# PV four steps behind the scores, a prologue whose two halves overlap, and products of zeros ahead of the first transposes

### Which function is being tuned?

```python
h = layernorm(x)
q, k, v = heads(h @ Wq), heads(h @ Wk), heads(h @ Wv)      # 16 heads x 1024 x 128
local = abs(i - j) < 32
glob = (i < 16) | (j < 16)
s = q @ k.T * 128 ** -0.5 + where(local | glob, 0, -inf)
x = x + unheads(softmax(s) @ v) @ Wo
def ternary(w):
    return clip(round(w / max(mean(abs(w)), 1e-8)), -1, 1)
g = gelu(layernorm(x) @ ternary(w1).T + b1)                # 1024 x 1024, exact gelu
out = x + g @ ternary(w2).T + b2
```

### What was edited?

- PV is four steps behind (`LAG = 4`, before 3). The copies of a head's first half (`outcopy(.., 0)`) move from step 7 of its phase to step 0 of the next, and POOL's `outputs` and `globalnorm` move with them. One more `attend` stands behind the last phase.
- In the prologue DVE takes the statistics and the scales of rows 512 to 1023 between the steps of the first half's scales, before the first transposes. ACT takes its second square root and its load of the Exp table before the first weights.
- The first K and Q block are computed in one function, `firstkeys`, by parts: first the high-by-high products of both blocks, then those with the weights' low parts, then those with the low part of x.
- PE runs 29 products of zeros (128x512 each) from the moment that `ph` is cleared, one more between `lay(0)` and `spread(0)`, and five after the first two transposes. Their results are read by nobody.
- In the last phase `ternary_transposes` move from steps 6 and 7 to behind `output(2, ..)`, all four together, and their copies on ACT behind `lasthigh`. `thresholds(0)` moves one phase earlier.

The diff, without the old helpers of DVE's prologue:

```diff
@@ -291,7 +291,7 @@
 
             return 16 * (p * 2 + a)
 
-        LAG = 3
+        LAG = 4
 
         def var(t):
             return 0 if t == 0 else 2 if t == ST - 1 else 1
@@ -475,12 +475,13 @@
                 nc.gpsimd.tensor_tensor(o[:, 1, :], of[:, quad, lo:512], o[:, 0, :], ALU.subtract).then_inc(s_olo, 1)
 
             def phase(p, a, work):
+                if a == 1:
+                    globalnorm(p)
+                if not (p is 0 and a == 0):
+                    outputs(p - 1 + a, 1 - a, 0)
+                work()
                 if not (p is 0 and a == 0):
                     outputs(p - 1 + a, 1 - a, 1)
-                work()
-                if a == 0:
-                    globalnorm(p)
-                outputs(p, a, 0)
 
             firstvalues()
             split(1, 1, None)
@@ -498,11 +499,13 @@
                 pair(p)
             nc.gpsimd.memset(halfs[:, :], 0.5).then_inc(s_mask, 1)
             phase(LAST - 1, 0, lambda: nexthead(NH - 2, 0, blk(LAST - 1, 0, 0)))
+            globalnorm(LAST - 1)
             rowscales(NH - 1, 1)
 
             pool.wait_ge(s_womx, NPAIR)
             pool.wait_ge(s_inv, 5 * NH)
             nc.gpsimd.tensor_tensor(woz[:, :], wom[:, :], invv[:, :], ALU.mult).then_inc(s_womx, 1)
+            outputs(LAST - 1, 0, 0)
             split(NH - 1, 1, blk(LAST - 1, 1, 0))
             outputs(LAST - 1, 0, 1)
             pool.wait_ge(s_womx, NPAIR + 4)
@@ -612,8 +615,8 @@
                                              accum_out=grs[:, :]).then_inc(s_ge, 1)
                     if s + 2 < ST or follows:
                         exp(*((p, a, s + 2) if s + 2 < ST else (p + a, 1 - a, s + 2 - ST)))
-                    if s == 4 + LAG and follows:
-                        outcopy(p, a, 0)
+                    if s == 0 and not (p is 0 and a == 0):
+                        outcopy(p - 1 + a, 1 - a, 0)
                     if s == LAG and not (p is 0 and a == 0):
                         outcopy(p - 1 + a, 1 - a, 1)
             def ternarycopy(i):
@@ -637,6 +640,9 @@
             for m in range(3):
                 act.dma_start(wst[:, 0, m, :, :], w_v[m][:, :, 0:DH]).then_inc(s_w[0], 16)
             root(1, slice(0, ST // 2))
+            root(7, slice(ST // 2, ST))
+            act.wait_ge(s_z, 1)
+            nc.scalar.activation(sd[:, 0:1], ph[:, 0, 0, 0:1], ACT.Exp).then_inc(s_warm, 1)
             act.wait_ge(s_inv, 5)
             for m in (MK, MQ):
                 nc.scalar.activation(wsp[:, 0, 0, m, :, :].rearrange("p c n -> p (c n)"),
@@ -644,11 +650,7 @@
                                      scale=rw[:, 0, m:m + 1]).then_inc(s_whi, 1)
             for i in range(2):
                 xthi(i, i, 0)
-            root(7, slice(ST // 2, ST))
-
             blockhi(0, 0, FIRST[0], 0)
-            act.wait_ge(s_z, 1)
-            nc.scalar.activation(sd[:, 0:1], ph[:, 0, 0, 0:1], ACT.Exp).then_inc(s_warm, 1)
             blockhi(1, 1, FIRST[1], 0)
             for i in range(2, 4):
                 act.wait_ge(s_xtlo, i - 1)
@@ -666,12 +668,10 @@
             phase(LAST, 1, LASTB, False)
 
 
-            ternarycopy(0)
             lasthigh(0)
-            ternarycopy(1)
             lasthigh(1)
-            ternarycopy(2)
-            ternarycopy(3)
+            for i in range(4):
+                ternarycopy(i)
             nc.scalar.activation(rs[:, 0:1], b1c[:, 0:1], ACT.Gelu).then_inc(s_warm, 1)
             xthi(4, 0, 0)
             xthi(5, 1, 0)
@@ -951,9 +951,9 @@
                         wolargest(p * 2)
                     if s % 2 == 1 and ((p is LAST - 1 and a == 1) or (p is LAST and a == 0)):
                         magnitude(1 - a, s // 2)
+                    if p is LAST and a == 0 and s == 7:
+                        thresholds(0)
                     if not follows:
-                        if s == 0:
-                            thresholds(0)
                         for n in ((), (), (), (0,), (1,), (2, 3), (4,), (5, 6, 7))[s]:
                             ternary(n)
 
@@ -981,19 +981,6 @@
                                 ALU.mult).then_inc(s_xn, 1)
 
 
...
             def weightlo(i, m):
 
                 dve.wait_ge(s_whi, i + 1)
@@ -1002,40 +989,60 @@
                                        wsp[:, 0, 0, m, :, :].rearrange("p c n -> p (c n)"), ALU.mult,
                                        ALU.subtract).then_inc(s_wlo, 1)
 
...
-            firststats(0)
-            largest(0, 48)
-            dve.wait_ge(s_id, 2)
-            firstnorm(0, head0)
-            firstbroad(4, 0)
-            firstbroad(5, 0)
-            scorescale(0, 0)
+            def secondstats(i):
+                if i == 0:
+                    dve.wait_ge(s_x[1], 16)
+                stats(4 + i)
+
+            def firsthead(i):
+                if i == 0:
+                    largest(0, 48)
+                    normed(0)
+                    normed(1)
+                    dve.wait_ge(s_id, 2)
+                    firstbroad(0, 0)
+                    normed(2)
+                    firstbroad(1, 0)
+                    normed(3)
+                    firstbroad(2, 0)
+                elif i == 3:
+                    firstbroad(4, 0)
+                    firstbroad(5, 0)
+                    scorescale(0, 0)
+
+            dve.wait_ge(s_x[0], 16)
+            for t in range(4):
+                stats(t)
+            aggregate(range(4), 1, 4)
+            dve.wait_ge(s_ln2, 1)
+            rownorm(slice(0, 4), 1, 0, secondstats)
+            aggregate(range(4, 8), 2, 8)
+            dve.wait_ge(s_ln2, 2)
+            rownorm(slice(4, 8), 2, 6, firsthead)
             weightlo(0, MK)
             weightlo(1, MQ)
             xtlo(0, 0, 0)
             xtlo(1, 1, 0)
+            for t in range(4, 8):
+                normed(t)
             largest(1, 48)
-            firststats(1)
-            firstnorm(1, head1)
+            firstbroad(0, 1)
+            firstbroad(1, 1)
+            blocklo(None, None, 0, FIRST[0], 0, n=0)
+            firstbroad(2, 1)
+            blocklo(None, None, 1, FIRST[1], 0, n=1)
+            xtlo(2, 0, 1)
             firstbroad(4, 1)
             firstbroad(5, 1)
-            xtlo(2, 0, 1)
             xtlo(3, 1, 1)
+            largest(0, 96)
             for i, name in enumerate(FIRST[:-1]):
-                if i:
+                if i > 1:
                     blocklo(None, None, i % 2, name, 0, n=i)
             dve.wait_ge(s_sc, 1)
             dve.wait_ge(s_mask, 16)
             least(0, 0, 0, wait=False)
             least(0, 0, 1, wait=False)
-            largest(0, 96)
 
             phase(0, 0, BESIDE[0], True, True)
             phase(0, 1, BESIDE[1], True, True)
@@ -1335,8 +1342,6 @@
                     if not follows:
                         for t, heads in AHEAD[s]:
                             output(t, heads)
-                        if s >= 6:
-                            ternary_transposes(s - 6)
 
             def lay(h):
 
@@ -1349,23 +1354,49 @@
                 mm(oo[1][:, h * 3:h * 3 + 3], m3[:, h, 2:3].to_broadcast([3, P]), identf[0:3, 0:3],
                    start=True, stop=True).then_inc(s_wt, 1)
 
+            def zeros(bank, n):
+                for _ in range(n):
+                    mm(oo[bank][:, :], ph[:, 0, 0, 0:P], ph[:, 1, :, :].rearrange("p l k -> p (l k)"), start=True, stop=True)
+
+            pe.wait_ge(s_z, 1)
+            zeros(1, 29)
             pe.wait_ge(s_id, 2)
             lay(0)
+            zeros(1, 1)
             spread(0)
-            for i in range(4):
-                if i >= 2:
-                    pe.wait_ge(s_xtlo, i - 1)
-                if i == 2:
-
-                    for n, name in enumerate(FIRST[0:2]):
-                        pe.wait_ge(s_xtlo, 2)
-                        pe.wait_ge(s_wlo, n + 1)
-                        project(name, n % 2, 0, 0, PARTS[name[0]])
-                        if n == 0:
-                            lay(1)
-                    spread(1)
-                    pe.wait_ge(s_wsp, 1)
-                transpose_xn(i, i % 2, i // 2, (i // 2) * 4 + 4)
+            transpose_xn(0, 0, 0, 4)
+            transpose_xn(1, 1, 0, 4)
+            zeros(0, 5)
+
+            def firstkeys():
+
+                def part(n, c, lw, lx):
+                    return mm(bk[n], wsp[:, 0, lw, (MK, MQ)[n], c, :], xT[:, c, lx, 0:512],
+                              start=c == 0 and lw == 0 and lx == 0, stop=c == KC - 1 and lx == 1)
+
+                for n in range(2):
+                    for c in range(KC):
+                        pe.wait_ge(s_whi, n + 1)
+                        pe.wait_ge(s_xthi, c + 1)
+                        part(n, c, 0, 0)
+                for n in range(2):
+                    pe.wait_ge(s_wlo, n + 1)
+                    for c in range(KC):
+                        part(n, c, 1, 0)
+                for n in range(2):
+                    for c in range(KC):
+                        pe.wait_ge(s_xtlo, c + 1)
```

(27 more changed lines are left out.)

### What does the profiler show before the change?

The page is one execution under the profiler, slowest core; times in us unless marked ns, Lnnn a source line. Parts: engine busy times, 40 slices in busy tenths (PEclk is TensorE's granted clock), DMA queues, the critical chain, the costliest instruction groups (busy, mean ns, idle before and its releaser), DMA issues.

```text
span 393.0 us, 12295 instructions
## 1 busy us (share of the span) xinstructions
PE 341.1 (87%) x4309; PEld 257.6 (66%) x4309; DVE 284.8 (72%) x920; ACT 228.2 (58%) x605; POOL 184.3 (47%) x211
## 2 busy tenths in 40 slices
PE   0677989898998999899899988979988599999976
PEld 0354758667775867667586775748567488875745
DVE  5968767786787778678777878695876981546681
ACT  1246866675777768477777867584775230425170
POOL 4242346284465728536472853764988900300300
PEclk9999989999999999899999999898999979999999
DMA  8703565545455454445545454654545110000002
GB/s 243 212 7 78 103 119 63 118 64 125 88 117 121 79 120 78 111 86 112 128 75 118 84 120 99 168 129 108 114 79 90 28 28 2 0 2 0 29 0 82
DMA packets 95536, 34.66 MB, mean 88 GB/s; under 512 B 74896, under 2 KB 95504, under 8 KB 95504
## 3 DMA queue, kind: packets, MB, share of 16 engines
q1 hardware_dynamic: 94688, 33.84, 40.7%
q10 hardware_dynamic: 816, 0.39, 0.4%
HBM read 11.67 MB, written 1.05 MB: 32 GB/s over the span
## 4 chain that ended last, share of the span: by engine, by line
PE 53%; DMA 10%; DVE 10%; issue 8%; SPq 5%; ACT 5%; POOL 0%; DVEq 0%; ACTq 0%; POOLq 0%
PE pj L1150 11%; PE oo L1189 9%; PE pj L1157 7%; DMA pt<-ph 5%; DMA vext<-v 5%; PE pj L1283 5%; PE tp L1174 4%; SPq L336 3%; PE ss L1174 3%; PE tp L1283 3%; PE pj L1196 3%; PE oo L1434 2%; DVE ph L807 2%; PE pj L1210 2%; DVE ot L1086 1%
## 5 line engine op out<-in xcount | busy, mean ns | idle before, releaser
L1150 PE MATMUL pj<-xT,wsp 128*128 128x512 f16 x384 | 97.7, 392 | 2.4 <-DVE xT L758 1.5
L1189 PE MATMUL oo<-pt,v 128*128 128x128 f16 (+1 forms) x384 | 42.7, 220 | 22.8 <-issue 10.7
L1150 PEld LDWEIGHTS pj<-xT,wsp 128*128 128x128 f16 x384 | 35.4, 100 | 35.9 <-issue 3.9
L472 POOL CAST ot<-of 128x512 f32 (+3 forms) x30 | 18.4, 615 | 78.1 <-ACT of L588 78.1
L1157 PE MATMUL pj<-wsp,xT 128*128 128x128 f16 x768 | 49.4, 222 | 0.0
L794 DVE CUSTOM_DVE_ANT_0 tp<-tp,mask,sc 128x208 f32<-128x208 f32 x64 | 28.1, 439 | 24.7 <-PE tp L1174 23.8
L1157 PEld LDWEIGHTS pj<-wsp,xT 128*128 128x128 f16 x768 | 45.6, 99 | 0.2
L1189 PE MATMUL oo<-pt,vext 80*128 80x128 f16 (+1 forms) x384 | 43.3, 222 | 0.0
L1189 PEld LDWEIGHTS oo<-pt,v 128*128 128x128 f16 x384 | 23.1, 97 | 24.5 <-issue 22.8
L572 ACT ACTIVATE tp<-tp,mn 128x208 f32<-128x208 f32 x64 | 26.1, 408 | 21.6 <-DVE mn L794 21.1
L475 POOL TENSOR_TENSOR ot<-of,ot 128x512 f32 (+3 forms) x30 | 34.2, 1141 | 7.5 <-POOL ot L472 7.5
(11 more groups left out here) (173 smaller groups left out, 751.7 us busy)
## 6 DMA issues: line engine op xcount, KB each, us to landing
vext<-v SPq DMA_DIRECT2D x32, 112.0 KB, 2.3
wo_st<-in_L_attn_Wo_dram SPq DMA_DIRECT2D x1, 2048.0 KB, 11.4
wst<-in_L_attn_Wk_dram SPq DMA_DIRECT2D x15, 128.0 KB, 2.3
wst<-in_L_attn_Wq_dram SPq DMA_DIRECT2D x15, 128.0 KB, 2.3
wst<-in_L_attn_Wv_dram SPq DMA_DIRECT2D x15, 128.0 KB, 2.4
x_sb<-_attn_hidden_states_dram SPq DMA_DIRECT2D x2, 512.0 KB, 5.3
vext<-v SPq DMA_DIRECT2D x32, 32.0 KB, 2.2
pt<-ph SPq DMA_TRANSPOSE x64, 3.1
```

What stands on the lines that cost most here:

```text
L472: nc.gpsimd.tensor_copy(o[:, 0, :], of[:, quad, lo:512]).then_inc(s_ohi, 1)
L1150: last = mm(bk[bank], wsp[:, a, lw, m, c, :], xT[:, c, lx, i * 512:(i + 1) * 512], start=n == 0, stop=n == len(passes) - 1)
L1189: last = mm(dst, w, m, start=i == 0, stop=i == 5)
```

### How long did it take before?

| | before |
|---|---|
| median of 3 runs | 396.9 us (396.35 to 402.36) |
| the profiled execution's own time | 394.96 us |
| its span | 393.0 us |
| PE busy | 341.1 us (87%) |
| DVE busy | 284.8 us (72%) |
| ACT busy | 228.2 us (58%) |
| POOL busy | 184.3 us (47%) |
| mean granted TensorE clock | 0.974 of full speed |

### Faster or slower?

The kernel now needs 7.1% less time.

The changed kernel takes 368.07 us, the median of 4 runs (367.46 to 370.22), against 396.8 us before: a ratio of 0.9289, 95% interval 0.924 to 0.9338. The span of the profiled execution fell from 393.0 to 368.4 us, by 24.6 us; the medians stand 28.7 us apart, because that execution was 1.8 us under its median before and 2.2 us over it after.

A forecast was written before the change was run, and what follows sets the result against it. The prediction took PE to set the pace in the phases, busy 31.31 of 33.50 us in one pair. Its terms: 396.9 - 15.5 (phases) - 4.5 (prologue) + 1 (end) = 378 us, between 369 and 388.

The forecast's parts named there:

- The step that failed: Phases: 15 to 16 of 22.7 us of PE's waits in front of PV come back; softmax paces some steps.
- The deduction of 7 us: Phases: the part of the 22.7 us in front of PV not counted as gain, because softmax through DVE and ACT sets the pace.
- a slow clock in the prologue alone: Prologue: PE is cold, the first eight transposes take 1.97 us, the later eight 1.06; zeros should raise the clock by then.
- The prologue: Start of the kernel: zeros raise the clock and the second transposes come near 18 instead of 22.28 us, worth about 4.5 us.
- The end: Last phase: moving the ternary transposes back fills little of PE's 4.46 us wait, and two hidden ones follow; 1 us lost.
- the new wait: Last phase: PE waits for the last head's low part on DVE, which stands behind the same ternary weights, instead of for them.
- the term of 15.5 us for the phases: Phases: gain from PV one step later, 2.1 us, which ends nearly every wait in front of PV before PE comes.

### Why the time fell by more than predicted

**The main cause.** PV four steps behind the scores instead of three, with the later copy and POOL's order that this needs, took the kernel from 395.1 to 368.77 us, 26.3 us, and so to within 0.7 us of the whole change (368.07 us). The later copy and POOL's order without the extra step gave nothing (398.28 beside 397.57 us). With PV put back to three steps and all else changed, the kernel took 390.6 us. Of the 19 waits in front of PV in the kernel before, 16, and 20.1 of their 22.7 us, stood ahead of the first PV of a phase. In the one read here, that PV starts at 126.11 us. The gather of the neighbours' values, for which the code has it wait, stands on one queue behind the transposes of the probabilities (PE's row, then the queue's):

```profile
126.11 0.32 PE L1189 MATMUL oo<-pt,v 128*128 128x112 f16 x3 [1.50 <-issue]
```

```profile
117.36 5.53 SPq L336 DMA_TRANSPOSE pt<-ph  x2
123.00 0.61 SPq L325 DMA_DIRECT2D vext<-v  x1
123.67 0.60 SPq L326 DMA_DIRECT2D vext<-v  x1
```

The gathers of this stretch took 2.1 to 2.3 us from issue to landing, so the last one lands about when PV starts; the profile puts this wait to "issue" and names no cause. One step, 2.1 us, is longer than most of these waits. The waits in front of PV fell from 22.7 to 3.0 us with the extra step and its order alone, and to 4.9 us in the whole change.

**The gain has two parts.** In the stage of the phases, from the first scores to the last phase, PE's idle time fell by 20.0 us. The rest, 5.8 us, is PE's products, which took less time at a granted clock of 0.99 instead of 0.97; one PV step of 0.66 us, moved out of the stage, is in it. Products of zeros in these waits, with PV still three steps behind, made the kernel 5.9 us faster (389.19 against 395.1, between 2.4 and 9.7 us by the interval) and took away the four dips to half clock that followed the waits. TensorE's two levels are 1.2 and 2.4 GHz, and six products of 512 columns took 2.44 us in such a dip and 1.30 outside of one. The Trainium skill, "TensorE: Matmul & The Clock Gate", section "HAM oscillation — how this bites in real kernels", describes waits for DMA between bursts of products that lower the clock for the next burst. The trace agrees in kind: six slow products, 2.44 us, stand behind a wait of 1.46 us.

**The step that failed: only 15 to 16 of the 22.7 us were counted, because the softmax chain through DVE and ACT would set the pace in some steps.** It hardly did: PE's idle time in the stage fell by 20.0 us, all its waits in front of PV are down to 4.9 us, and in the pair of phases read from 100.48 us PE is busy in all 30.72 us, DVE in 26.23. The trace before pointed to this. What DVE waited for in its softmax (line 794) between 40 and 240 us, before and then after (total us, times, longest us):

```profile
DVE tp L794 <- PE tp L1174: 19.5, 19, 2.7
...
DVE ss L794 <- PE ss L1174: 4.4, 11, 0.6
```

```profile
DVE ss L794 <- PE ss L1181: 5.6, 13, 1.1
...
DVE tp L794 <- PE tp L1181: 2.3, 6, 1.1
```

The softmax had waited 23.9 us for PE's scores, and 7.9 us are left after. Time that an engine waits for PE is room that it has before it can set the pace. The deduction of 7 us had no row behind it.

**A term left out: the clock in the phases.** The prediction used a slow clock in the prologue alone and read the phases from one pair with a granted clock of 1.00. Over all the phases it was 0.97, and from 152 to 164 us 0.86. In the two traces PE's products in this stage were busy for 5.8 us less after the change, 0.66 us of it moved work.

**The prologue was put too high:** 4.5 us were forecast, 2.3 came. The second half's transposes start at 19.98 us, forecast near 18. In its program they come after a wait of 1.68 us between the parts of the first K and Q block, for head 1's weight maximum, which DVE now takes after the second half's norm. The zeros are worth nothing here: they shorten the ten products after them from 3.85 to 2.59 us, but without them the kernel took 368.39 us, and the first scores came at 26.27 against 26.25 us.

**The end was put too low:** 1 us of loss was forecast, 3.55 came in the profiled execution. The forecast had the last head's low part on DVE as the new wait; 1.92 us of that came, and ahead of it 4.41 us for POOL's part of Wo, which it had not named. In the run without the zeros the same end took 97.64 us (366.7 less 269.06), 1.8 us more than before: there the 57 output products after the wait took 6.38 us, in the changed kernel 8.05, with a granted clock of 0.57 from 294 to 298 us. So 1.8 to 3.6 us of loss roughly cancel the prologue's gain, which is why the step of lag alone is as fast as the whole.

The direction and the mechanism in the phases, a wait of mostly under 2 us covered by one step of 2.1 us, were right; the term of 15.5 us for the phases measured 25.85. The misses in the prologue (2.2 us) and at the end (2.5 us) went the other way. So the stages of the traces give 24.6 us where 19 were forecast; the other 4.1 us to the medians' 28.7 are the distance of the two profiled executions from their medians and belong to no stage. What stays open is why the rest of the change is worth 4.5 us at three steps (390.6 us) and 0.7 at four: 2.2 us are the earlier first scores, the order alone gave none, and the rest is of the size of the interval, 2.4 to 6.8 us.

### What carries over to other kernels?

When the bounding engine stalls for a transfer once in each period, compare that wait with one step: more distance between producer and consumer can pay the whole stall, where buffers allow it. Look at whether the other engines wait for the bounding one before you deduct for them. Count the products after a stall as well as the stall itself: here those behind it at half clock were a cost of their own on TensorE, and the granted clock over all periods showed it where one clean period did not.

### What did the runs show of the hardware that was not expected?

In the phases of the kernel before, TensorE's products fell to half clock behind waits of 1.46 to 2.58 us, and not behind each: a wait of 1.94 us that ended at 55.60 us had a dip behind it (granted clock 0.50 from 58 to 60 us), one of 1.94 us that ended at 92.54 us had none (1.00 from 92.5 to 96 us). In the changed kernel one dip (0.50 from 244 to 246 us) stands behind a wait of 0.70 us.

In the last phase one operation of DVE on the same shape takes between 0.75 and 2.0 us. The changed kernel, all four on the first weights (ns: min, median, max, then first and last start in us):

```profile
L877 DVE SCALAR_TENSOR_TENSOR xT<-w1st,tq,wst x4: 752/1680/2012, 276.0 to 284.6; 128x512 f16<-128x512 f32 x4
```

and what POOL did around those of 1.8 us and more, in its timeline:

```profile
275.72 1.70 POOL L463 TENSOR_TENSOR wo_sp<-wsc,wo_sp 128x768 f16<-128x768 f32 x1
...
284.20 1.64 POOL L461 TENSOR_TENSOR wo_sp<-wo_st,wos 128x768 f16<-128x768 f32 x1
```

The Trainium skill, "SBUF — State Buffer", section "SBUF: two separate sides", says that DVE and GpSimd (POOL) take turns on one shared pair of ports, a whole instruction at a time, when DVE reads two operands from SBUF and GpSimd reads there too. The trace agrees: DVE's operation of 275.96 us takes 2.01 us and ends 0.55 us after POOL's of 275.72; the fastest of the four takes 0.75 us. The other two slow ones, of 1.52 and 1.84 us, end 0.55 and 0.56 us after a POOL operation that had started before them. No run here took POOL's work away, so the cause is read, not shown.
